# First attention of an eight-core block kernel: biases in one row, value products in column halves, first projection from high and low half-precision parts

## The diff under test

The value bias goes through Wo once: `bias` multiplies it, spread over 128 columns, by Wo, and VectorE adds the product to the projection's bias in `bias_tile`; GpSimd adds that tile to the residual rows of each batch (`add_bias`), and both bias matmuls go. The two column halves of a value product alternate instead of following one another. Wo and the heads are split into a high and a low half-precision part (ScalarE makes the high part, `heads_high`, GpSimd the low part, `heads_low`), and a projection is the sum of high x high, high x low and low x high (`PASSES`).

```diff
         if n + 1 < B:
             yield "turn", n + 1, 0
             yield "turn", n + 1, 1
+        if n == 0:
+            yield ("bias",)
...
-BY_DVE = ("key_norms", "query_norms")
+BY_DVE = ("key_norms", "query_norms", "bias")
...
-                for n, name in enumerate(("L0_xattn_bo", "L0_xattn_bv")):
-                    sp.dma_start(bias_raw[:, n], io[name].rearrange("(a n) -> a n", a=1)).then_inc(loaded["bias"], 16)
+                sp.dma_start(value_bias[:, :], io["L0_xattn_bv"].rearrange("(k p) -> p k", p=P), allow_slow_non_contiguous=True).then_inc(loaded["bias"], 16)
+                sp.dma_start(g.bias_tile[:, :], io["L0_xattn_bo"].rearrange("(a n) -> a n", a=1).to_broadcast([P, D])).then_inc(loaded["bias"], 16)
...
-                sp.wait_ge(s["bias_lo"], 1)
-                sp.dma_start(g.bias_rows[1:2], bias_low[:, :]).then_inc(s["bias_placed"], 16)
...
-                nc.gpsimd.memset(g.ones_rows[:, :], 1.0 / WS)
-                nc.gpsimd.memset(g.bias_rows[:, :, :], 0.0).then_inc(s["bias_zeroed"], 1)
...
                 def residual(n, half):
                     wait_out(pool, "project", n, half)
+                    pool.wait_ge(s["biased"], n + 1)
                     rows = g.res[:, TPB * n + 2 * half:TPB * n + 2 * half + 2, :]
                     nc.gpsimd.tensor_tensor(rows, rows, y[:, half], ALU.add).then_inc(s["residual"], 1)
...
 
+                def add_bias(b):
+                    rows = g.res[:, TPB * b:TPB * (b + 1), :]
+                    pool.wait_ge(s["normed"], TPB * (b + 1))
+                    pool.wait_ge(s["out_dve"], outs_by(TASK[("bias",)], True) + 1)
+                    nc.gpsimd.tensor_tensor(rows, rows, bc(g.bias_tile[:, :], 1, TPB), ALU.add).then_inc(s["biased"], 1)
+
+                def heads_low(h):
+                    n, m = divmod(h, 2)
+                    pool.wait_ge(s["heads_hi"], h + 1)
+                    nc.gpsimd.tensor_tensor(heads_parts[:, n % 2, 1, m], heads_t[:, n % 2, m], heads_parts[:, n % 2, 0, m],
+                                            ALU.subtract).then_inc(s["heads_lo"], 1)
+
                 norm(0, range(TPB))
                 norm(1, range(TPB))
                 for n in range(B + 2):
                     for half in range(2):
+                        if 0 < 2 * n + half <= H:
+                            heads_low(2 * n + half - 1)
                         if n >= 2:
                             residual(n - 2, half)
                         if n + 2 < B:
                             norm(n + 2, (0, 1) if half == 0 else (2, 3))
                         if n < B:
                             square_queries(n, half)
+                    if n < B:
+                        add_bias(n)
...
                 def value_rows(n):
                     b = bank()
-                    for e in range(2):
-                        out = ps[KEYS * e:KEYS * (e + 1), b, 0:PAIRS * HD]
-                        nc.tensor.matmul(out, g.ones_rows[:, 0:KEYS],
-                                         g.bias_rows[:, 1].rearrange("c (p e d) -> c e p d", e=2, d=HD)[:, e], start=True, stop=False)
-                        for k in range(KC):
-                            last = nc.tensor.matmul(out, ctx_t[:, k, KEYS * n:KEYS * (n + 1)],
+                    for k in range(KC):
+                        for e in range(2):
+                            last = nc.tensor.matmul(ps[KEYS * e:KEYS * (e + 1), b, 0:PAIRS * HD], ctx_t[:, k, KEYS * n:KEYS * (n + 1)],
                                                     wv[:, k, :].rearrange("c (p e d) -> c e p d", e=2, d=HD)[:, e],
-                                                    start=False, stop=(k == KC - 1))
+                                                    start=(k == 0), stop=(k == KC - 1))
                     last.then_inc(s["task"], 1)
...
                 def project(n, half):
                     b = bank()
-                    pe.wait_ge(s["heads"], 2 * n + 2)
+                    pe.wait_ge(s["wo_lo"], 1)
+                    pe.wait_ge(s["heads_lo"], 2 * n + 2)
                     for t in range(2):
                         out = ps[:, b, D * t:D * (t + 1)]
                         q = P * (2 * half + t)
-                        nc.tensor.matmul(out, g.ones_rows[:, :], g.bias_rows[:, 0], start=True, stop=False)
                         for k in range(KC):
-                            last = nc.tensor.matmul(out, heads_t[:, n % 2, k, q:q + P], wo[:, k, :], start=False, stop=(k == KC - 1))
+                            for i, (x, y_part) in enumerate(PASSES):
+                                last = nc.tensor.matmul(out, heads_parts[:, n % 2, x, k, q:q + P], wo_parts[:, y_part, k, :],
+                                                        start=(k == 0 and i == 0), stop=(k == KC - 1 and i == 2))
+                    last.then_inc(s["task"], 1)
+
+                def bias():
+                    b = bank()
+                    pe.wait_ge(s["bias_wide"], 1)
+                    for k in range(KC):
+                        last = nc.tensor.matmul(ps[:, b, 0:D], bias_wide[:, k, :], wo[:, k, :], start=(k == 0), stop=(k == KC - 1))
                     last.then_inc(s["task"], 1)
...
-                pe.wait_ge(s["bias_placed"], 16)
...
@@ -857,6 +879,7 @@
                         turn(n + 1, 1)
                     if n == 0:
                         pe.wait_ge(loaded["wo"], 16)
+                        bias()
                     if n >= 2:
...
-                    nc.scalar.copy(y[:, half].rearrange("p t d -> p (t d)"), ps[:, b, :]).then_inc(s["out"], 1)
+                    nc.scalar.mul(y[:, half].rearrange("p t d -> p (t d)"), ps[:, b, :], 1.0 / WS).then_inc(s["out"], 1)
+
+                def heads_high(h):
+                    n, m = divmod(h, 2)
+                    act.wait_ge(s["heads"], h + 1)
+                    if n >= 2:
+                        wait_task(act, "project", n - 2, 1)
+                    nc.scalar.copy(heads_parts[:, n % 2, 0, m], heads_t[:, n % 2, m]).then_inc(s["heads_hi"], 1)
...
                                 exps(h)
+                            if h == 0:
+                                act.wait_ge(loaded["wo"], 16)
+                                nc.scalar.mul(wo_parts[:, 0], wo[:, :, :], WS).then_inc(s["wo_hi"], 1)
+                            if 0 < n <= B:
+                                heads_high(h - 1)
                             if n >= 2:
                                 project(n - 2, 1)
...
@@ -985,6 +1020,7 @@
                                 keys(n - 1, 1)
                             if n < B:
                                 exps(h)
+                                heads_high(h - 1)
...
-                dve.wait_ge(s["bias_zeroed"], 1)
-                nc.vector.tensor_scalar(g.bias_rows[0:1], bias_raw[:, :], WS, None, ALU.mult).then_inc(s["bias_hi"], 1)
-                dve.wait_ge(s["bias_hi"], 1)
-                nc.vector.scalar_tensor_tensor(bias_low[:, :], bias_raw[:, :], WS, g.bias_rows[0:1], ALU.mult,
-                                               ALU.subtract).then_inc(s["bias_lo"], 1)
+                for k in range(KC):
+                    last = nc.vector.tensor_scalar(bias_wide[:, k, :], g.ident32[:, :], 0.0, value_bias[:, k:k + 1], ALU.mult, ALU.add)
+                last.then_inc(s["bias_wide"], 1)
...
                     if n >= 2:
-                        wait_task(dve, "project", n - 2, 1)
+                        dve.wait_ge(s["heads_lo"], h - 3)
                     nc.vector.scalar_tensor_tensor(heads_t[:, n % 2, m], ps_v, LIFT, recip[:, :], ALU.mult, ALU.mult).then_inc(s["heads"], 1)
...
                         h = 2 * n + half
                         if n < B:
                             mask_and_fill(h)
+                            if h == 0:
+                                w = TASK[("bias",)]
+                                dve.wait_ge(s["task"], w + 1)
+                                dve.wait_ge(s["wo_hi"], 1)
+                                nc.vector.scalar_tensor_tensor(wo_parts[:, 1], wo[:, :, :], WS, wo_parts[:, 0], ALU.mult,
+                                                               ALU.subtract).then_inc(s["wo_lo"], 1)
+                                nc.vector.tensor_tensor(g.bias_tile[:, :], g.bias_tile[:, :], ps[:, 6 + w % 2, 0:D],
+                                                        ALU.add).then_inc(s["out_dve"], 1)
...
-            nc.tensor.matmul(ps[:, 6, 0:D], g.ones_rows[:, :], g.bias_rows[:, 0], start=True, stop=False)
             for k in range(KC):
-                last = nc.tensor.matmul(ps[:, 6, 0:D], r.heads_t[:, k], r.wo[:, k, :], start=False, stop=(k == KC - 1))
+                last = nc.tensor.matmul(ps[:, 6, 0:D], r.heads_t[:, k], r.wo[:, k, :], start=(k == 0), stop=(k == KC - 1))
...
+            chain(nc.vector.tensor_tensor(g.res[:, u, :], g.res[:, u, :], g.bias_tile[:, :], ALU.add))
...
-        g.bias_rows = sb("bias_rows", [32, 2, D], F16)
```

(20 more changed lines are left out.)

## The program it belongs to

```python
x = x + xattn0(layernorm(x), ctx, mask0, Wq, bq, Wk, bk, Wv, bv, Wo, bo)   # changed here
x = x + ffn0(layernorm(x))            # quantised by the peak over the whole batch
x = x + xattn1(ctx, ctx, layernorm(x), mask1, Wo1, bo1)
x = x + moe1(layernorm(x))

def xattn0(h, ctx, mask, ...):        # B=16, S=512, D=256, 16 heads of 16, 64 keys
    q, k, v = heads(h @ Wq + bq), heads(ctx @ Wk + bk), heads(ctx @ Wv + bv)
    score = q @ k.T / sqrt(16) * mask
    score = where(score == 0, -1e9, score)
    return merge(softmax(score) @ v) @ Wo + bo
```

## The kernel as it stood

| | before |
|---|---|
| median of three runs | 919.31 us (918.67 to 922.03) |
| the profiled execution's own time, its span | 919.78 us, 918.0 us |
| spans of the eight cores | 891.8 to 918.0 us |
| granted TensorE clock, mean of core 5 (the profiled one) | 0.881 |
| busy over the span: TensorE, VectorE, ScalarE, GpSimd | 698.8, 676.3, 485.5, 240.0 us |
| first and last copy of a projection out of its bank | 69.1 and 360.3 us from the start |

### One profiled run, no edit

The page is one execution under the profiler, slowest core; times in us unless marked ns, Lnnn a source line. Parts: engine busy times, 40 slices in busy tenths (PEclk is TensorE's granted clock), DMA queues, the critical chain, the costliest instruction groups (busy, mean ns, idle before and its releaser), DMA issues. The chain is left out here.

```text
span 918.0 us, 11170 instructions; the slowest of 8 cores (891.8 to 918.0 us)
## 1 busy us (share of the span) xinstructions
PE 698.8 (76%) x3796; PEld 358.7 (39%) x3796; DVE 676.3 (74%) x1132; ACT 485.5 (53%) x681; POOL 240.0 (26%) x238
## 2 busy tenths in 40 slices
PE   2799999999999995176666665396617963999996
PEld 0333344443444432132222223253514851566663
DVE  2596687767777785899999999276635754788886
ACT  2255454445655554286888998275224641444431
POOL 2333333334344423899920000200010010000000
PEclk9788888889999998598999999599765975999999
DMA  5840011000001130521210000000110002111101
GB/s 137 225 148 15 4 41 41 11 12 12 12 12 24 54 131 15 180 97 53 87 40 1 0 1 0 24 1 0 50 31 10 2 1 86 52 52 52 49 5 46
DMA packets 30548, 41.70 MB, mean 45 GB/s; under 512 B 4115, under 2 KB 24854, under 8 KB 30230
## 3 DMA queue, kind: packets, MB, share of 16 engines
q1 hardware_dynamic: 30294, 40.41, 14.5%
q0 software_dynamic: 192, 0.52, 0.2%
HBM read 26.24 MB, written 14.68 MB: 45 GB/s over the span
## 5 line engine op out<-in xcount | busy, mean ns | idle before, releaser
L1559 PE MATMUL psum<-w_gu,ffn_in_h 128*128 128x512 f16 x384 | 98.8, 397 | 60.2 <-ACT ffn_in_h L1645 43.4
L1655 ACT ACTIVATE ffn_x<-psum 128x1536 f16<-128x1536 f32 x64 | 94.6, 1478 | 25.3 <-DVE ffn_in_fold L1792 22.1
L2280 PE MATMUL psum<-res,moe_w 128*128 128x512 f16 x408 | 95.5, 386 | 15.6 <-DVE moe_w L2330 15.6
L728 POOL TENSOR_TENSOR res<-res,front_y 128x512 f32<-128x512 f32 x32 | 40.6, 1267 | 177.8 <-ACT front_y L923 177.8
L1035 DVE SCALAR_TENSOR_TENSOR wide<-wide 128x1024 f32<-128x1024 f32 x64 | 82.4, 1288 | 2.2
L1559 PEld LDWEIGHTS psum<-w_gu,ffn_in_h 128*128 128x128 f16 x384 | 34.1, 101 | 116.5 <-ACT ffn_in_h L1645 50.7
L1479 POOL TENSOR_SCALAR res<-res,rstd,shift 128x256 f32<-128x256 f32 x64 | 78.0, 1231 | 0.0
L798 PE MATMUL psum<-front_wo,wide 128*128 128x256 f32 x256 | 77.8, 429 | 0.0
L1032 DVE SCALAR_TENSOR_TENSOR wide<-psum,wide 128x1024 f32<-128x1024 f32 x44 | 53.6, 1219 | 32.2 <-issue 28.8
L786 PE MATMUL psum<-wide,front_wq 128*128 128x512 f32 x128 | 70.9, 681 | 1.0 <-ACT wide L911 0.8
L937 ACT ACTIVATE wide<-wide 128x1024 f32<-128x1024 f32 x64 | 64.4, 1056 | 1.0 <-DVE wide L1035 0.7
(11 more groups left out here) (303 smaller groups left out, 1298.8 us busy)
## 6 DMA issues: line engine op xcount, KB each, us to landing
res<-x SPq DMA_DIRECT2D x16, 512.0 KB, 10.1
h_spill<-res SPq DMA_DIRECT2D x32, 256.0 KB, 2.4
moe_raw<-expert_cols SPq DMA_DIRECT2D x17, 384.0 KB, 3.2
wide<-mask0T SPq DMA_DIRECT2D x22, 128.0 KB, 2.9
k_spill<-keys SPq DMA_DIRECT2D x1, 2048.0 KB, 7.2
v_spill<-values SPq DMA_DIRECT2D x1, 2048.0 KB, 12.5
front_mask<-mask0T SPq DMA_DIRECT2D x10, 128.0 KB, 2.9
front_ctx_t<-ctx_T SPq DMA_DIRECT2D x1, 1024.0 KB, 8.6
```

Of the source, the lines that this page charges most:

```text
L1559: last = nc.tensor.matmul(g.psum[:, 3 * j + b, :], h16[:, n % 2, k, j, :], w_gu[:, 0, k, S * b:S * (b + 1)], start=(k == 0), stop=(k == KC ...
L1655: nc.scalar.activation(x[:, n % 2, j, GATE:UP + 1, :].rearrange("p m n -> p (m n)"), banks, ACT.Abs, scale=1.0 / WS)
L2280: last = nc.tensor.matmul(g.psum[:, 2 * (u % 2) + q, :], w[:, x % WBUF, a, at:at + INTER], h_t[:, b, k, c * S:(c + 1) * S], start=(k == 0 ...
```

## On the chip

New time over old: 1.050, so slower.

The changed kernel takes 966.97 us (median of 10 runs; 919.66 before, 10 runs): 47 us slower, a ratio of 1.050 with a 95% interval of 1.048 to 1.053. The profiled execution has a span of 964.5 us, and its cores lie close together, 958.3 to 964.5 us. Before, cores 0 to 3 ended at 892 to 897 us, and the time was set by two cores with a lower TensorE clock, core 5 with 918.0 us. Runs differ by the clock that the cores were granted: the kernel before takes about 919 us where some cores have 0.88 over the run and 901 to 902 us where all have 0.90 or more (two runs on the second chip of the experiments), and the ratio leaves out its one run at 966 us and the changed kernel's three at 1004 to 1007 us (one die at 0.77 to 0.80).

The account below looks back on a forecast made before the run. The prediction took ScalarE and GpSimd working by turns to bound the batch, at 21.6 us against 18.8. Twelve batches add 34 us, the ends return some 8 and cost about 4: +30, 949 us, range 926 to 972.

Parts of the forecast that it names:

- TensorE sets the pace before, and the order takes the pace from it: In projection batches TensorE, busy 17.35 of 18.18 us, sets the pace; afterwards queue order makes ScalarE and GpSimd take turns.
- A batch becomes the sum of the two engines' work: Per batch, ScalarE's 10.96 us, GpSimd's 10.26 and four handovers at 0.1 each add to 21.6, 2.8 above 18.8.
- GpSimd's term: GpSimd's share of a batch: its 7.72 us plus two low parts taken as residuals, 2 x 1.27, giving 10.26.
- Twelve batches, 2.8 us each: 34: Twelve batches have the whole chain of turns, each 2.8 us above 18.8, adding 34 us.
- At the two ends of the stage: Shorter chains in the first and last two batches return some 8 us; longer last projection and delayed early batches cost about 4.
- +30: Predicted net change of the whole kernel in us: +34 from twelve batches, some 8 returned, about 4 added.
- The other side: GpSimd's turn hides beside ScalarE's work, TensorE stays the limit, 40 us come off: 879 us; faster by over 0.5% given 0.10.
- its 40 us: TensorE's shorter projections and value products save 2.5 to 3 us a batch, about 40 in all, if TensorE stays the limit.

## Review

### Why the prediction was right in direction and short in size

The cause, shown: in each half batch, GpSimd's first piece of work is the low part of the heads, which waits for ScalarE's high part at the end of ScalarE's half; ScalarE's next half begins with a query bias that waits for GpSimd's square, which stands behind that low part. So the two engines work by turns. With the low part moved to the end of GpSimd's half, and nothing else altered, the kernel took 882.3 us, not 967.0; with only the wait for the high part put back at the head of the half, and the low part still at the end, it took 980.0.

- *TensorE sets the pace before, and the order takes the pace from it.* Right. TensorE's busy share of the projections' stretch fell from 95% (278 of 292 us) to 77% (255 of 333), and between 100 and 400 us ScalarE stood idle 107.8 us ahead of its query biases, GpSimd 151.1 us ahead of its low parts.
- *A batch becomes the sum of the two engines' work: ScalarE's 10.96 us, GpSimd's 10.26 and four handovers, estimated at 0.1 each: 21.6.* The form was right, one term was missing and one too large. Over twelve batches that lie in the middle of the stage, ScalarE's own work took 11.0 us a batch, GpSimd's turn 8.9 and the handovers 0.34 (read from the starts and ends in the timeline). GpSimd's term was read in a batch in which one pair of normalisations took 2.12 us; here a pair takes 1.1. The missing term is 2.84 us a batch: ScalarE waits inside its own turn, over the twelve batches 15.1 us for VectorE's mask fills, 10.4 for VectorE's heads and 8.5 for TensorE's key products. Together that is the measured 23.08. The largest share goes back to the bias row: VectorE's mask fill took 2.94 us, not 1.23, where GpSimd was adding that row, and ScalarE's exponentials waited for it. The prediction gave the bias row no term at all; with its addition left out the waits for fills were 1.6 us (100 to 340 us) and the kernel took 949.3 us, so it costs 17.6.
- *Twelve batches, 2.8 us each: 34.* Measured 12 x (23.08 - 20.55) = 30.4. That these lie close is luck, as two errors all but cancel: the batch came out 1.5 dearer, and the old one was 20.55 in these twelve, not the 18.8 that an average over the cheap last batches gave. On the slowest core before, the granted clock was 0.81 between 100 and 200 us. On core 0, at 1.00, the old batch was 18.8, and that core went from 893.4 to 964.5 us: it lost 71 us, of which the slowest core had lost some 25 already. Why some cores before had 0.81 and others 1.00 over the same work stays open.
- *At the two ends of the stage, shorter chains in the first and last two batches return 8 us, and slower early batches and the last projection cost 4.* This step failed. The stretch ahead of the twelve batches grew by 4.9 us, but the one behind them grew by 8.6 where the 8 were to come back. At the start GpSimd stood idle 14.04 us ahead of its first low part, as VectorE had the split of Wo, the statistics of three batches and two fills ahead of the first heads; at the end ScalarE still waited for squares (3.05 and 3.56 us) and fills, and the clock was 0.66 between 380 and 400 us, where before it was 1.00 between 330 and 361; which of these made the 8.6 was not separated. With 2.6 us in the rest of the kernel, +30 became +47, and 949 became 967.
- *The other side: GpSimd's turn hides beside ScalarE's work, TensorE stays the limit, and its 40 us come off: 879 us.* With the low part last the turn hides and the kernel takes 882.3 us, but that this is near 879 is luck too. TensorE's work did shrink as forecast: a half projection takes 1.41 us from its start to what follows (2.56 before) and a value product 0.66 us (1.56 before). But TensorE does not stay the limit: VectorE is busy 198 of 200 us, as its fills meet GpSimd's low parts and additions and wait for them (1.86 us each between 100 and 340 us, not 1.23). So a batch takes 17.14 us, 1.7 less than the 18.8 of the core at 1.00 before, not 2.5 to 3 less, and that core gains 17 us (893.4 to 876.3). The rest of the 37 between the medians is the lower clock of the slowest cores before.
- The half-precision products themselves save nothing here. With the full-precision projection kept and the biases and value products as changed, the kernel took 875.9 us, 6.4 less than with the products in their best order here. On TensorE a half projection is shorter with them, 1.41 us against 1.92, but the parts bring GpSimd's and VectorE's work with them.

### What to carry to other kernels

A piece of work added to an engine with time to spare can cost far more than its length: look at what it waits for, and at who waits for what stands behind it in the same queue. If that closes a ring between two engines, their times add instead of overlapping, and the cure is to put the piece behind the work that others need, provided that nobody needs the piece itself sooner. Take the price of a steady loop from whole loops of the core that sets the time, and price its ends by themselves. Before a gain is put down to a change, compare cores with the same granted clock.

### What the hardware showed

VectorE and GpSimd held each other up for whole instructions. In the changed kernel VectorE's mask fill, an instruction on 128x1024 elements with both inputs in SBUF, began at 249.03 us while GpSimd's addition of the bias row ran from 248.53 to 250.88, and ended at 251.97, 1.09 us after the addition. On this core 13 fills began beside such an addition. All of them ended 1.08 to 1.10 us after it, whether they are recorded with 1.86 us or with 2.96, and the addition kept to its 2.35 us or, behind an earlier fill, 3.35. A fill takes 1.23 us alone, so nearly all of its work came behind the addition: it waited, it did not run slower. It goes the other way, too: six additions began while a fill ran, and all ended 2.21 to 2.22 us after that fill. With the low part last in GpSimd's half, a low part begun at 221.88 beside a fill of 221.78 to 223.01 took 2.15 us, not 1.16.

```profile
221.78 1.23 DVE L1069 SCALAR_TENSOR_TENSOR wide<-wide 128x1024 f32<-128x1024 f32 x1
221.88 2.15 POOL L746 TENSOR_TENSOR front_heads_parts<-wide,front_heads_parts 128x512 f16<-128x512 f32 x1
```

VectorE's mask product, whose first input is in PSUM, was not held up: in the changed kernel one took 1.22 us in the middle of an addition.

```profile
227.85 3.35 POOL L741 TENSOR_TENSOR res<-res,bias_tile 128x1024 f32<-128x1024 f32 x1
228.90 1.22 DVE L1066 SCALAR_TENSOR_TENSOR wide<-psum,front_mask 128x1024 f32<-128x1024 f32 x1
```

The Trainium skill, "SBUF — State Buffer", section "Who interferes with whom", has it that a VectorE instruction with two SBUF inputs contends with a GpSimd instruction that reads SBUF, and that the order of issue decides who waits. The traces agree: 2.94 against 1.23 us where the addition came first, and 2.15 against 1.16 where the fill did.
